# A three-layer graph kernel: attention scores of layers two and three as slopes in SBUF, and a first weight turned on chip

### Which function is being tuned?

```python
h = relu(layernorm(x))
h = elu(gat_layer(h, mask, W1, ...4 heads of 128, concatenated))
x = x + gat_layer(h, mask, W2, ...1 head of 256)
h = relu(layernorm(x))
x = x + third(h, adj, W, a)

def gat_layer(x, mask, W, a_src, a_dst, bias):
    xl = x @ W
    e = leaky_relu((xl . a_src)[source] + (xl . a_dst)[target], 0.2)
    attn = softmax(where(mask, e, -1e9), over sources)
    return attn^T @ xl + bias

def third(h, adj, W, a):
    Wh = h @ W
    e = leaky_relu((Wh @ a1)[i] + (Wh @ a2)[j], 0.2)
    attention = softmax(where(adj > 0, e, -9e15), over j)
    attention = where(attention < its 16th largest in the row, 0, attention)
    return elu(attention @ Wh)
```

### What was edited?

The turned first weight is no longer loaded: TensorE turns it with eight transposes (w1T) from the first weight, which now comes in two DMAs, and ScalarE and VectorE copy it out. The adjacency of graph 0 is loaded before x of graph 1. The inverse deviation of both layer norms is no longer multiplied in before the transposes; it is multiplied in where the projections leave PSUM. Layer c drops termsT, terms and t: VectorE takes both score columns (ends), TensorE turns the source column, spread over 128 partitions, into a row in one bank (r_c), and ScalarE adds the target and takes the slope into SBUF in one instruction for each half. Layer d does the same with r_d in place of its six products. The first attention's scores lie by head instead of by half. The third layer's last two additions change places. There are other warm-up products, and all five engines have new orders and TensorE new banks (not shown).

```diff
-WARM = {"warmA": 13, "warmB": 5}
+WARM = {"warmA": 13, "warmB": 4, "warmC": 4, "warmD": 4, "warmE": 4}
...
             load(0, x_in, x, in_x)
-            sp.dma_start(w1_sb, w1.rearrange("(k p) n -> p k n", p=P)).then_inc(in_w1, 16)
+            for k in range(KC):
+                sp.dma_start(w1_sb[:, k], w1[k * P:(k + 1) * P, :]).then_inc(in_w1[k], 16)
             sp.dma_start(att_sb[:], att).then_inc(in_att, 16)
             sp.dma_start(b1_in[:], b1.rearrange("(o d) -> o d", o=1)).then_inc(in_b1, 16)
+            load(0, adjT, adj_turned, in_adjT)
             load(1, x_in, x, in_x)
-            sp.dma_start(w1T, w1_turned.rearrange("(h f) k -> f h k", f=F)).then_inc(in_w1T, 16)
-            load(0, adjT, adj_turned, in_adjT)
             load(2, x_in, x, in_x)
             load(3, x_in, x, in_x)
...
+            def centre(b, n, dst, src, less, less_ready, turned, done):
+                pool.wait_ge(*less_ready)
                 wait(pool, turned, half(b, n, 2))
-                nc.gpsimd.tensor_scalar(dst[b % 2][:, n, :], src[:, n, :], less[b % 2][:, n:n + 1],
-                                        scale[b % 2][:, n:n + 1], ALU.add, ALU.mult).then_inc(done, 1)
+                nc.gpsimd.tensor_scalar(dst[b % 2][:, n, :], src[:, n, :], less[b % 2][:, n:n + 1], 1.0, ALU.add, ALU.mult).then_inc(done, 1)
...
-            def l_c_step(b):
-                act.wait_ge(t_c_mm, whole(b))
-                slope(banks_of("t_c", None, b)[0]).then_inc(l_c_done, 1)
+            def l_b_of(b, i):
+                act.wait_ge(t_b_mm[i], whole(b))
+                for h in PAIRS[i]:
+                    last = slope(banks_of("t_b", None, b)[h])
+                last.then_inc(l_b_done[i], 1)
+            def l_c_step(b, n):
+                act.wait_ge(r_c_mm, whole(b))
+                wait(act, pT_c_mm, half(b, n, 2))
+                nc.scalar.activation(s_c[b % 2][:, n, :], banks_of("r_c", None, b)[0][:, 0:N], ACT.Prelu, bias=ends_c[b % 2][:, n, 1:2],
+                                     scale=1.0, alpha=1 / SLOPE).then_inc(l_c_done, 1)
             def l_d_step(b, n):
                 act.wait_ge(r_d_mm, whole(b))
-                act.wait_ge(target_d_done, half(b, n))
                 wait(act, p_d_done, half(b, n, 2))
-                nc.scalar.activation(s_d[b % 2][:, n, :], banks_of("r_d", None, b)[0][:, 0:N], ACT.Prelu, bias=target_d[b % 2][:, n:n + 1],
-                                     scale=-SLOPE, alpha=1 / SLOPE).then_inc(l_d_done, 1)
+                nc.scalar.activation(s_d[b % 2][:, n, :], banks_of("r_d", None, b)[0][:, 0:N], ACT.Prelu, bias=ends_d[b % 2][:, n, 1:2],
+                                     scale=1.0, alpha=1 / SLOPE).then_inc(l_d_done, 1)
...
             def wh_out_step(b, n):
-                act.wait_ge(target_d_done, half(b, n))
+                act.wait_ge(ends_d_done, half(b, n))
                 wait(act, o_d_mm, half(b, 1, 2))
-                evacuate(wh[b % 2][:, n, :], banks_of("whH", n, b)[0][:, 0:D3], wh_done)
+                nc.scalar.activation(wh[b % 2][:, n, :], banks_of("whH", n, b)[0][:, 0:D3], ACT.Identity, scale=rstd_d[b % 2][:, n:n + 1]).then_inc(wh_done, 1)
...
             def xl_outA(b, n):
                 dve.wait_ge(xlA_mm, half(b, n))
+                dve.wait_ge(rstd_a_done, whole(b))
                 wait(dve, o_b_mm[0], half(b, 1, 2))
                 if b == 0:
                     dve.wait_ge(b1_done, 1)
-                nc.vector.scalar_tensor_tensor(xl[b % 2][:, n, 0:GW], banks_of("xlHA", n, b)[0][:, 0:GW], 1.0, b1_row[:, 0:GW],
-                                               ALU.add, ALU.add).then_inc(xlA_done, 1)
+                nc.vector.scalar_tensor_tensor(xl[b % 2][:, n, 0:GW], banks_of("xlHA", n, b)[0][:, 0:GW], rstd_a[b % 2][:, n:n + 1], b1_row[:, 0:GW],
+                                               ALU.mult, ALU.add).then_inc(xlA_done, 1)
...
+            def ends_c_step(b, n):
+                dve.wait_ge(xl_c_mm, half(b, n))
+                wait(dve, l_c_done, half(b, n, 2))
+                if b == 0:
+                    dve.wait_ge(b2_done, 2)
+                nc.vector.scalar_tensor_tensor(ends_c[b % 2][:, n, :], banks_of("xl_cH", n, b)[0][:, D2:D2 + 2], -SLOPE, ends_c_less[:],
+                                               ALU.mult, ALU.add).then_inc(ends_c_done, 1)
...
+            def ends_d_step(b, n):
                 dve.wait_ge(wh_mm, half(b, n))
                 wait(dve, l_d_done, half(b, n, 2))
-                nc.vector.tensor_scalar(target_d[b % 2][:, n:n + 1], banks_of("whH", n, b)[0][:, D3 + 1:D3 + 2], -SLOPE, None, ALU.mult).then_inc(target_d_done, 1)
+                dve.wait_ge(rstd_d_done, whole(b))
+                nc.vector.tensor_scalar(ends_d[b % 2][:, n, :], banks_of("whH", n, b)[0][:, D3:D3 + 2], rstd_d[b % 2][:, n:n + 1], -SLOPE,
+                                        ALU.mult, ALU.mult).then_inc(ends_d_done, 1)
...
             def elu_d_step(b, n):
+                dve.wait_ge(ry_done, half(b, n))
+                dve.wait_ge(u_d_done, half(b, n))
+                u = u_d[b % 2][:, n, :]
+                nc.vector.scalar_tensor_tensor(u, u, 1.0, r_d[b % 2][:, n, :], ALU.min, ALU.add).then_inc(out_done, 1)
+            def last_add(b, n):
                 dve.wait_ge(r_d_done, half(b, n))
-                u = u_d[b % 2][:, n, :]
-                nc.vector.scalar_tensor_tensor(u, u, 1.0, r_d[b % 2][:, n, :], ALU.min, ALU.add).then_inc(elu_done, 1)
-            def last_add(b, n):
-                dve.wait_ge(elu_done, half(b, n))
-                dve.wait_ge(out_done, half(b, n) - 1)
-                u = u_d[b % 2][:, n, :]
-                nc.vector.tensor_tensor(u, u, y[b % 3][:, n, :], ALU.add).then_inc(out_done, 1)
...
+            def w1_turned():
+                dst = take_banks(pe, "w1T", None, None)
+                pe.wait_ge(ident_done, 1)
+                pe.wait_ge(in_w1[0], 16)
+                pe.wait_ge(in_w1[1], 16)
+                for h in range(H):
+                    for k in range(KC):
+                        at = h % 2 * D + k * P
+                        last = nc.tensor.transpose(dst[h // 2][:, at:at + P], w1_sb[:, k, h * F:(h + 1) * F], ident[:])
+                    if h % 2 == 1:
+                        last.then_inc(w1T_mm, 1)
             def wa1():
                 dst, = take_banks(pe, "wa1", None, None)
-                pe.wait_ge(fills_done, 1)
-                pe.wait_ge(in_w1T, 16)
+                pe.wait_ge(w1T_done[0], 1)
+                pe.wait_ge(w1T_done[1], 1)
                 pe.wait_ge(in_att, 16)
...
-            def termsT_c_step(b):
-                terms(b, "termsT_c", parts_c, parts_c_done, termsT_c_mm)
-            def t_c_step(b):
-                score_step(b, "t_c", terms_c[0], terms_c_done, t_c_mm)
...
+            def source_row(b, name, ends, ready, done):
+                dst = take_banks(pe, name, None, b)[0]
+                pe.wait_ge(ready, half(b, 1))
+                for n in range(NC):
+                    last = nc.tensor.transpose(dst[:, n * P:(n + 1) * P], ends[b % 2][:, n, 0:1].to_broadcast([P, P]), ident[:])
+                last.then_inc(done, 1)
             def r_d_step(b):
-                dst, = take_banks(pe, "r_d", None, b)
-                pe.wait_ge(hT_lo_d_done, half(b, 1))
-                if b == 0:
-                    pe.wait_ge(source_lo_done, 1)
-                products = [(w, h, k) for h, w in ((hT_hi_d, source_hi), (hT_hi_d, source_lo), (hT_lo_d, source_hi)) for k in range(KC)]
-                for at, (w, h, k) in enumerate(products):
-                    last = nc.tensor.matmul(dst[:, 0:N], w[:, k, :], h[b % 2][:, :, k, :], start=(at == 0), stop=(at == len(products) - 1))
-                last.then_inc(r_d_mm, 1)
+                source_row(b, "r_d", ends_d, ends_d_done, r_d_mm)
+            def r_c_step(b):
+                source_row(b, "r_c", ends_c, ends_c_done, r_c_mm)
```

More of the change, by code:

```diff
@@ L318, in take_banks @@
                     pe.wait_ge(read, 1)
+                elif counts == "one each":
+                    pe.wait_ge(read[place], 1)
                 elif counts == "whole":
@@ L324, in take_banks @@
                     pe.wait_ge(read, half(ub, 1))
+                elif counts == "last half first":
+                    pe.wait_ge(read, half(ub, 1 - place))
                 else:
-                    pe.wait_ge(read, half(ub, place // 2))
+                    pe.wait_ge(read[place // 2], half(ub, 1))
             return [bank[:, k, :] for k in banks]
@@ L398, in w3_low, with inverse_spread @@
                 nc.gpsimd.tensor_tensor(w3_lo[:, :, 0:D3], w3_sb, w3_hi[:, :, 0:D3].bitcast(F32), ALU.subtract).then_inc(w3_lo_done, 1)
-            def inverse_spread(b, veps, rstd, veps_done, xn_done, done):
+            def inverse_spread(b, veps, rstd, veps_done, used, done):
                 pool.wait_ge(veps_done, whole(b))
-                wait(pool, xn_done, half(b, 1, 2))
+                for sem_used in used:
```

(137 more changed lines are left out.)

256 lines of the change are left out of this document (110 added, 146 removed).

### Where does the old version spend its time?

One profiled execution on the slowest core, in us unless ns is written; L12 is line 12 of the kernel. 1 busy time (PEld: TensorE's weight loads), 2 busy tenths in 40 slices (PEclk: granted clock), 3 DMA queues, 4 the chain that ended last, 5 costly groups with the idle time before them and its releaser, 6 DMA issues.

```text
span 113.8 us, 2575 instructions; the slowest of 8 cores (109.8 to 113.8 us)
## 1 busy us (share of the span) xinstructions
PE 101.2 (89%) x724; PEld 89.8 (79%) x724; DVE 83.5 (73%) x355; ACT 81.4 (72%) x231; POOL 56.5 (50%) x91
## 2 busy tenths in 40 slices
PE   5982599999999999999999999999999997796750
PEld 2320599879989999989889999999998996764430
DVE  6409026798737995489879887596878989999942
ACT  4032020499889998999998899977699448879870
POOL 6061500469830396999797667413406874002340
PEclk9998555899999999999999999999999999999998
DMA  2999998960000000000000000000000110000132
GB/s 51 177 259 298 261 272 204 334 218 10 0 0 0 9 0 0 3 3 6 0 0 0 0 6 0 0 6 0 6 0 0 46 46 0 0 9 0 49 138 92
DMA packets 6864, 7.12 MB, mean 63 GB/s; under 512 B 577, under 2 KB 6337, under 8 KB 6850
## 3 DMA queue, kind: packets, MB, share of 16 engines
q1 hardware_dynamic: 6850, 6.96, 22.4%
HBM read 5.91 MB, written 1.05 MB: 61 GB/s over the span
## 4 chain that ended last, share of the span: by engine, by line
PE 78%; issue 6%; ACT 5%; DVE 3%; DMA 3%; POOL 2%; ACTq 0%; DVEq 0%; POOLq 0%
PE bank L990 18%; PE bank L1079 13%; PE bank L966 12%; PE bank L1013 11%; PE bank L996 9%; PE bank L933 3%; PE bank L1060 3%; DMA x_in<-in_x 3%; PE bank L920 2%; PE bank L983 2%; PE bank L1131 2%; ACT p_d L528 2%; ACT r_d L622 2%; POOL xn_a L416 1%; PE bank L914 1%
## 5 line engine op out<-in xcount | busy, mean ns | idle before, releaser
L432 POOL TENSOR_SCALAR s_b<-s_b,inv_b 128x256 f32<-128x256 f32 x32 | 15.3, 496 | 12.1 <-DVE inv_b L799 12.1
L528 ACT ACTIVATE s_b<-s_b,min_b 128x256 f32<-128x256 f32 x32 | 16.0, 513 | 0.3 <-DVE min_b L716 0.3
L1079 PE MATMUL bank<-pT_b,xl 128*128 128x128 f32 x128 | 15.8, 275 | 0.0
L1079 PEld LDWEIGHTS bank<-pT_b,xl 128*128 128x128 f32 x128 | 15.0, 192 | 0.0
L420 POOL TENSOR_TENSOR h1T_lo<-h1T,h1T_hi 128x512 fp32r<-128x512 f32 x8 | 10.2, 1286 | 6.2 <-DVE h1T L810 6.1
L716 DVE CUSTOM_DVE_ANT_0 s_b<-bank,maskT 128x256 f32<-128x256 f32 x32 | 11.8, 420 | 0.7 <-ACT bank L540 0.6
L540 ACT ACTIVATE bank<-bank 128x512 f32<-128x512 f32 x20 | 10.7, 590 | 1.5 <-PE bank L1060 1.2
L404 POOL TENSOR_TENSOR rstd_a<-veps_a,minus_half 128x2 f32<-128x2 f32 x4 | 2.8, 699 | 15.5 <-DVE veps_a L740 15.5
L456 POOL TENSOR_TENSOR u_d<-u_d,y 128x256 f32<-128x256 f32 x6 | 4.6, 775 | 11.6 <-DVE u_d L889 11.6
L990 PE MATMUL bank<-w_hi,hT_hi_a 128*128 128x264 f32 (+1 forms) x32 | 10.2, 336 | 0.0
L503 ACT ACTIVATE pT_b<-bank 128x512 f32<-128x512 f32 x16 | 9.1, 598 | 0.7 <-PE bank L966 0.7
(11 more groups left out here) (145 smaller groups left out, 299.2 us busy)
## 6 DMA issues: line engine op xcount, KB each, us to landing
x_in<-in_x SPq DMA_DIRECT2D x4, 256.0 KB, 8.3
adjT<-in_adj_turned SPq DMA_DIRECT2D x4, 256.0 KB, 8.8
adj_d<-in_adj SPq DMA_DIRECT2D x4, 256.0 KB, 8.4
out_x<-u_d SPq DMA_DIRECT2D x8, 128.0 KB, 1.7
s_b<-in_w SPq DMA_DIRECT2D x1, 512.0 KB, 6.3
s_b<-in_w_turned SPq DMA_DIRECT2D x1, 512.0 KB, 9.5
u_b<-in_w_turned SPq DMA_DIRECT2D x1, 512.0 KB, 9.8
h1T<-in_w SPq DMA_DIRECT2D x1, 512.0 KB, 10.8
```

Of the source, the lines that this page charges most:

```text
L432: last = nc.gpsimd.tensor_scalar(s[:, n, h, :], s[:, n, h, :], inv_b[b % 2][:, n, h:h + 1], 1.0, ALU.mult, ALU.mult)
L528: last = nc.scalar.activation(dst[:, i, :], src[:, i, :], ACT.Exp, bias=bias[:, i:i + 1], scale=-1.0, accum_out=sums[:, i:i + 1])
L1079: last = nc.tensor.matmul(to, xl[b % 2][:, k, h * F:(h + 1) * F], pT_b[b % 2][:, n, h, k, :], start=(k == 0), stop=(k == KC - 1))
```

### How long did it take before?

| | |
|---|---|
| median of 3 timed runs | 115.05 us (113.88, 115.05, 115.10) |
| span of the profiled execution, slowest core | 113.8 us |
| spans of the eight cores | 109.8 to 113.8 us |
| TensorE busy | 101.2 us, 89% |
| VectorE / ScalarE / GpSimd busy | 83.5 / 81.4 / 56.5 us |
| TensorE in the chain of waits | 78% |
| DMA | 7.12 MB, nearly all in the first 22 us |

### What happened to the run time?

New time over old: 0.941, so faster.

The changed kernel took 107.59 us (median of 4 runs, 107.33 to 107.95), the kernel before 114.53 us beside it (113.88 to 115.10). The ratio is 0.941, with an interval of 0.936 to 0.946: 6.9 us faster. Ratios in this text leave out runs in which a die was disturbed; medians and ranges hold all runs.

What follows compares the result with a forecast made beforehand. TensorE was taken to bound the middle, ScalarE right behind, with weight waits and half clock ahead of it. 115.05 - 4.4 (start) - 2.7 (middle) + 1.0 (warm-ups) - 1.0 (end) gave about 107.9 us, between 104.0 and 112.0.

Steps and rivals of the forecast that it cites:

- The start: Before the first scores: first-layer weight turned on TensorE, tiny products 2.2 us earlier, clock held by warm-ups; 4.4 us in all.
- the 1.7 of the forecast: At the start: if warm-ups hold the clock, sixteen tiny products cost about 1.9 us instead of 3.54, 1.7 more gained.
- the 1.0 for the projections: At the start: the first projections, at granted clock 0.50 from 15 to 20 us, may give 1.0 us.
- The middle: Layers two and three: 5.3 us less TensorE work, of which about half, 2.7 us, reaches the end.
- 1.0 for warm-ups: Warm-up products that don't fit in waits cost about 1.0 us.
- The end: Last addition goes beside the exponential, and the variance's power leaves the path to the transposes: 1.0 us together.
- the discount for ScalarE: In the middle: with ScalarE at 96%, only about half of 5.3 us less TensorE work counts, 2.7 us.
- The way to the other side: Clock falls at start, transposes and warm-ups double, third layer's row opens bubbles: about 117 us; 0.06 slower by over 1%.
- the variance's power leaving the path to the transposes: Named under the end, sharing its 1.0 us with the last addition going beside the exponential.

### Why was the prediction right?

The time was forecast at 107.9 us and is 107.59. The kernel is 6.9 us faster (ratio 0.941, 0.936 to 0.946), and the main cause is the start: TensorE no longer waits for a turned weight and no longer loses its clock before the first attention scores. On the slowest core of each profile these scores begin at 16.9 us and not at 22.0, and the granted clock from 15 to 20 us is 1.00 on all cores and was 0.50 there. The second cause is the lighter middle: from the start of the first scores to the end every core took 91.7 to 91.9 us and now takes 87.5 to 88.9. The profiled execution of the kernel before was a long one; by the medians of the slowest core's spans the start gives some 3.8 of the 6.9 us and the rest 3.0, an estimate. The direction and these two causes are as forecast, but the sizes of the terms were off in both directions, and that they add up so closely is in part luck.

**The start, forecast at 4.4 us.** The forecast said that making the turned weight on chip lets the sixteen tiny products start 2.2 us earlier, that a full clock makes them 1.7 us shorter and the first projections 1.0. These add up to 4.9; it counted 4.4 without saying what takes 0.5 off. On the slowest cores the first scores were done at 22.99 us and are done at 17.37, so it was 5.6 us. The tiny products start at 9.33 us instead of 12.70, 3.4 us earlier, but this core got its weight latest of the eight: over all cores they start at 9.9 to 12.7 us before and 8.6 to 9.3 after, 2.1 us earlier on average, as forecast. They take 1.89 us instead of 3.54, the 1.7 of the forecast. Between them and the first scores lie 5.7 us instead of 5.9, so of the 1.0 for the projections 0.2 is left, as 0.9 us of warm-ups and 1.0 us for the bias now stand there. The scores themselves give 0.4.

The runs show that the start needs both its parts. With the turned weight loaded again and all else as changed the kernel took 113.47 us; without the 16 later warm-up products it took 112.99 us. Either alone loses 5.4 to 5.9 of the 6.9 us. These are no shares of the gain, as 3.5 us of TensorE work added in the middle cost another 3.6 us: with either part left out the changed kernel loses its clock too, and its first scores begin as late as 21.2 and 23.1 us on the slowest core. That the clock counts for more than the later load is seen in one execution with the weight loaded: a core that waited 2.8 us for it fell to half clock and ended at 111.2 us, one that waited 1.3 us kept its clock and ended at 106.3, and only 0.6 us between them is the later weight. With that load but 12 more idle products in the gap the ratio to the kernel before went from 0.988 to 0.961, though the median of all its times fell only from 113.47 to 112.03 us.

**The middle, forecast at 2.7 less 1.0 for warm-ups.** The forecast let only half of 5.3 us of lighter TensorE work reach the end, because ScalarE was busy for 96% of the stretch. This step failed. With 3.5 us of useless transposes added to TensorE's work the kernel took 111.16 us, 3.6 us more: all of it counts, and a neighbour at 96% held nothing back. On the core whose granted clock was 1.00 from the first scores on in both profiles (109.8 us long before, 104.0 after) TensorE is busy for 79.9 us behind the start of the first scores instead of 84.1, and the way to the end is 4.0 us shorter. Part of it are the first layer's scores, 1.8 us cheaper (3.8 to 2.0 us for the same 32 products), which the forecast had not seen in the diff. Of the four later groups of warm-ups the one ahead of the tiny products cost nothing, as these began at 9.42 us without it and at 9.33 with it. The other three stand in the chain with 2.7 us, against 1.1 for the five products of the kernel before: 1.6 us more where the forecast had 1.0, and what part of that fills waits is not shown. And the slowest cores give 1.0 us back near the end, which nobody priced; it is seen in the third layer's output products. Before, after on the slowest core, and after on a core that kept its clock:

```profile
L1013 PE MATMUL bank<-wh,pT_d 128*128 128x256 f32 x32 | 7.9, 384 | 0.6 <-issue 0.3 <-ACT pT_d L503 0.3
```

```profile
L1022 PE MATMUL bank<-wh,pT_d 128*128 128x256 f32 x32 | 9.3, 424 | 0.0
```

```profile
L1022 PE MATMUL bank<-wh,pT_d 128*128 128x256 f32 x32 | 8.2, 383 | 0.0
```

Of their 1.4 us 1.1 are again clock: on the slowest core TensorE waits 2.1 us for VectorE's last p_d and then runs at 0.50 from 98 to 100 us. The core that kept the clock there waits 2.0 us at the same place. It had first scores at 16.2 us and ended at 104.0, 87.8 us on; the slowest took 88.8.

**The end, forecast at 1.0 us.** The last products end 4.84 us before the span's end in the kernel before and 4.49 after: 0.35 us. The last addition is still in the chain, as L902 below; the forecast had it beside the exponential. ScalarE's two steps for a half still run one behind the other, but the relu (L626) comes first now, so the addition no longer stands behind both. That is one ScalarE step less, and fits the 0.35 us. Behind the start of the first scores the slowest core is 3.0 us faster in all, where middle, warm-ups and end were forecast to give 2.7: the discount for ScalarE was too large, and the warm-ups, the lost clock and the end took that back. The last steps of the changed kernel:

```profile
101.61 0.47 ACT u_d L619
...
102.10 0.48 ACT r_d L626
...
102.61 0.44 DVE r_d L902
...
103.07 0.42 DVE u_d L895
```

**The way to the other side** was that the clock falls all the same. It did not at the start of the changed kernel, but it is a real one: the same new start, put into the old kernel, kept the clock on only two cores of eight, and the kernel took 113.62 us, 0.9 us less than before. So the start is not a part that can be moved by itself. In the old kernel the bias and the transposes stand directly behind it, in the changed one the first projections; that this makes the difference is likely, but no run moves them alone. The forecast's other point, the variance's power leaving the path to the transposes, was tested by no run either.

**What stays open.** Whether the banks by head or the dropped wait made the first scores cheaper: with the old order of heads alone they stayed at 2.0 us and the kernel at 107.74. For sharing the array among small products, "TensorE: Matmul & The Clock Gate" of the Trainium skill (Part 3, "Packing small matmuls") says that products in different strips of 32 rows run at the same time. The trace of the changed kernel agrees in that eight products of 0.33 us each take 0.44 us together; the kernel before used the same strips and took 0.88.

### What carries over to other kernels?

Read the granted clock by stretch and core before pricing a start: here a core that waited 2.8 us for one weight ended 4.9 us behind one that waited 1.3, and the slowest of eight cores decides. Take the wait away by making the operand on chip, fill what is left with idle products, and see by leaving each out alone whether the pair holds the clock. What a run loses when one part is left out is not that part's share of the gain; for shares, cut the span at a point that both kernels have, as here at the first scores. A neighbour engine that was 96% busy was no reason to discount work taken off a full engine; put the work back and measure.

### What was not expected of the hardware?

- The clock also fell without a gap. In the old kernel with the new start, core 6 was busy for all of 10 to 20 us and went from 1.00 to 0.50 near 13 us, during two products of one row, behind sixteen products of two columns and four warm-ups; cores 1 and 4 had the same program and kept 1.00. No run here tells which of that work is to blame.
- The clock is lost by core: in the kernel with the turned weight loaded, one execution had cores at 106.3 and at 111.2 us.
- Near the end of the changed kernel TensorE waits 2.0 us on one core and 2.1 us on another; the first keeps 1.00, the second runs at 0.50 from 98 to 100 us.
- 32 products of four rows took 3.8 us with two heads to a bank and a wait in their midst, and 2.0 us with a bank for each head and none.
